# A graph layer with an expert layer behind it: selection matrices in operations of 256 columns, and the small weights loaded from another queue

## The chip, the cores and the metric

The kernel runs on one core of a Trainium2 chip. The metric is device time in microseconds (us), median of the runs. The engines are named as the profile names them: PE (TensorE), DVE (VectorE), ACT (ScalarE), POOL (GpSimd) and SP (SyncE), and PEld for PE's weight loads. PEq, ACTq, SPq and so on are the queues in which an engine issues instructions and DMAs.

## The reference

6250 nodes of 256 features, 200000 edges sorted by destination. A message-passing layer is added to `x`, then a mixture of 8 experts (top 2) is added to that. Cut to what matters:

```
h   = layernorm(x) projected by W_lin1 (64x64 blocks), times node_vec1    # (6250, 256)
w   = silu(edge_attr_8 @ fc_w0 / sqrt(8)) @ fc_w1 / 8                     # (200000, 256)
mid = products of w, h[src] (gathered rows) and edge_attr_4               # 512 values an edge
y   = segment_sum(mid, dst) / 4                                           # (6250, 512)
x   = x + c_s * (self term, W_sc) + c_x * (y @ W_lin2) * node_vec1
t   = layernorm(x);  x = x + t + sum over e of top2(softmax(router t))_e * (gelu(t w1_e + b1_e) w2_e + b2_e)
```

## The kernel before, in words

There are two stages, each an `nc.Block` in which every engine has its own program written out by hand; semaphores order them.

**Stage 1** makes `h` for 49 tiles of 128 nodes, in 25 pairs of tiles p = 0..24. `x` is loaded in eight pieces. DVE takes the statistics of a piece and writes normalized pairs to `xn` (three buffers, L371); PE transposes a pair into `tps` (L322, two buffers); ACT copies it out to `X_all` (L285); PE multiplies it by `wlin_s` into `lin_ps` (L315); ACT copies that to `hrow` (`h_of`, L276, four buffers); SP stores `hrow` to `h_table` in HBM (L214). The copy of pair p needs the store of pair p-4 to have landed. ACT's program also issues the loads of the small weights (`wsc_s`, `wl2` at its start, L259 to L262; the router, the biases, `fc0_s`, `fc1_s` behind pair 6, L289 to L295), waits for all eleven behind pair 14 and scales `wsc_s` and `wl2` with four multiplications (L298 to L301). SP's program also issues six loads behind pair 8 (L216 to L221) and seven behind pair 12 (L142 to L152). When all engines have ended stage 1, stage 2 begins.

**Stage 2** walks 98 groups g of 2048 edges. A group has four steps q = 0..3 of four tiles of 128 edges, so there are 392 steps. Four groups are a block (r = g % 4 is the group's place in it); one block yields about 256 finished nodes, a chunk, which the later groups take through the self term, the norm, the router and the eight experts in between the steps. In each step:

- POOL gathers four times 128 rows of `h_table` by `src_s` into `xs` (L771, 1564 gathers in all, two groups of buffers; before a step it waits until `mid` of eight steps earlier is made);
- PE makes `w_ps` (`second_layer`, L940; two buffers);
- DVE makes `sel` of the step (`select`, L1155): for each edge and each of 4 factors of `edge_attr_4`, 32 columns of `eq` (one compare a group, L1145) times the factor, so 16 x 32 = 512 columns; then `mid` (`messages`, L643 to L645), three products of `w_ps` and `xs`;
- PE sums `mid` by `sel` into `y_ps` (`sum_up`, L651 and L653).

PE's order of a group is: w_ps of q, something of a chunk (an expert's two layers L517 to L519 and L560, or `to_yT` L474, `bias_mms` L509 and so on), then the sum of step q-1. DVE's order is `eq`, then for each q: `sel`, `mid`, something of a chunk. In a group with r = 3 this is the router (`choose`, L608 to L627, some 20 small operations in a row) between `mid` of q = 2 and `sel` of q = 3; PE's first sum in the next group needs that last `mid`.

The step as DVE's program has it:

```
select(g, v, half, r, i, 0)
messages(g, v, k, 0)
```

Of the kernel before, what the change touches and what calls it, by code (L numbers as in the profile page):

```python
# [11 lines left out]
ALU = mybir.AluOpType  # L12
# [3 lines left out]
P = 128  # L16
N, E = 6250, 200000
MUL, NB, RN = 64, 8, 64
# [3 lines left out]
SUBS, QS = 4, 4  # L22
# [8 lines left out]
RANKS = P // SUBS  # L31
# [12 lines left out]
C_S = float(np.float32(np.sin(np.pi / 8.0)))  # L44
C_X = float(np.float32(np.cos(np.pi / 8.0)))
INV_M = 1.0 / np.sqrt(MUL)
OUT_SCALE = float(C_X / np.sqrt(2 * MUL) / np.sqrt(16.0) / np.sqrt(RN))
INV_SQRT3 = float(1.0 / np.sqrt(3.0))
# [49 lines left out]
def gnn_moe(nc, x, z, zt, src, dst, dst_nat, firsts, bases, sh, e8, wlin, wsc, fc0, fc1, w_l20, w_l21,  # L98
# [5 lines left out]
    with ExitStack() as whole:  # L104
        def sb(name, shape, dt=F32, ctx=whole):
            return ctx.enter_context(nc.sbuf_tensor(name, shape, dt))
# [8 lines left out]
        wl2 = sb("wl2", [P, 2, MUL])  # L115
        wsc_s = sb("wsc_s", [P, 2, P])
        router_s = sb("router_s", [P, 2, NE])
        b1_s = sb("b1_s", [P, NE, 2])
        b2_s = sb("b2_s", [NE, D])
        fc0_s = sb("fc0_s", [48, P])  # L120
        fc1_s = sb("fc1_s", [P, D])
# [7 lines left out]
        sh_s = [sb(f"sh_s{k}", [P, BLK * GT, 4]) for k in range(2)]  # L129
# [11 lines left out]
        def load_src(sp, b, half):  # L141
            sp.dma_start(src_s[half][:, :], src[bass.ds(b, 1), :, :].rearrange("b p t -> (b p) t")).then_inc(src_in[half], 16)  # L142
# [14 lines left out]
        with ExitStack() as cx, ExitStack() as c1:  # L157
# [4 lines left out]
            def sem(name):  # L162
                return c1.enter_context(nc.semaphore(name))
# [26 lines left out]
            w_in, wl_in, z_in, dst_in, base_in = sem("w_in"), sem("wl_in"), sem("z_in"), sem("dst_in"), sem("base_in")  # L190
# [9 lines left out]
            def pair_tiles(p):  # L200
                return min(CT, NT - CT * p)
# [4 lines left out]
            with nc.Block() as block:  # L206
                @block.sync
                def _(sp):
                    sp.dma_start(dst_a[:, :], bass.AP(dst_nat.tensor, 0, [[GROUP, NG], [1, GROUP + 1]])).then_inc(dst_in, 16)
                    sp.dma_start(base_i[:, :, :], firsts).then_inc(dst_in, 16)  # L210
                    for p in range(PAIRS):
                        u, n = p % 4, pair_tiles(p)
                        sp.wait_ge(h_ready, p + 1)
                        sp.dma_start(h_table.rearrange("(t p) d -> p t d", p=P)[:, CT * p:CT * p + n, :], hrow[u][:, 0:n, :]).then_inc(h_out[u], 16)  # L214
                        if p == PAIRS // 3:
                            sp.dma_start(dst_i[:, :], dst[:, 0:NG * GT]).then_inc(base_in, 16)  # L216
                            sp.dma_start(base_b[:, :, :].rearrange("p g j -> p (g j)"),
                                         bases.rearrange("j g -> (j g)")[None, 0:NG * SUBS].to_broadcast((P, NG * SUBS))).then_inc(base_in, 16)
                            for j in range(SUBS):
                                sp.dma_start(ncol_i[j * RANKS:(j + 1) * RANKS, :],  # L220
                                             bases[SUBS + j:SUBS + j + 1, :].to_broadcast((RANKS, NG))).then_inc(base_in, 16)  # L221
                        if p == PAIRS // 2:
                            for k in range(2):
                                load_src(sp, k, k)
                                load_sh(sp, k, k)
                                load_e8(sp, k, k)
                            load_z(sp, 0)
                    for u in range(4):
                        sp.wait_ge(h_out[u], 16 * len(range(u, PAIRS, 4)))
# [25 lines left out]
                @block.scalar  # L255
                def _(act):
                    act.dma_start(zcol[:, :], zt).then_inc(z_in, 16)
                    act.dma_start(wlin_s[:, :, :], wlin).then_inc(w_in, 16)
                    act.dma_start(wsc_s[:, :, :], wsc).then_inc(wl_in, 16)  # L259
                    act.dma_start(wl2[:, 0, :], w_l20).then_inc(wl_in, 16)  # L260
                    for h in range(2):
                        act.dma_start(wl2[(1 - h) * MUL:(2 - h) * MUL, 1, :], w_l21[h * MUL:(h + 1) * MUL, :]).then_inc(wl_in, 16)  # L262
                    act.wait_ge(w_in, 16)
                    act.mul(wlin_s[:, :, :], wlin_s[:, :, :], float(INV_M)).then_inc(w_scaled, 1)
                    act.wait_ge(const_ready, 1)

                    def deviation(c):
                        a, b = LOADS[c]
                        act.wait_ge(var_ready, c + 1)
                        act.activation(std[:, a:b], mv[:, a:b, 1], ACT.Sqrt, bias=eps_col[:, 0:1]).then_inc(std_ready, 1)  # L270

                    def h_of(p):
                        u, n = p % 4, pair_tiles(p)
                        act.wait_ge(lin_ready, p + 1)
                        since(act, h_out[u], 16 * (p // 4))
                        act.copy(hrow[u][:, 0:n, :], lin_ps[p % 2][:, 0:n, :]).then_inc(h_ready, 1)  # L276
                    deviation(0)
                    done = 1
                    for p in range(PAIRS):
                        n = pair_tiles(p)  # L280
                        while done < len(LOADS) and done <= load_of(CT * p + n - 1) + 1:
                            deviation(done)
                            done += 1
                        act.wait_ge(tr_ready, p + 1)
                        act.copy(X_all[:, CT * p:CT * p + n, :], tps[p % 2][:, 0:n, :]).then_inc(xnT_ready, 1)  # L285
                        if p > 0:
                            h_of(p - 1)
                        if p == 6:
                            act.dma_start(router_s[:, :, :], router_t).then_inc(wl_in, 16)  # L289
                            act.dma_start(b1_s[:, :, :], b1).then_inc(wl_in, 16)  # L290
                            act.dma_start(b2_s[:, :], b2).then_inc(wl_in, 16)
                            for h in range(2):
                                act.dma_start(fc0_s[32 * h:32 * h + 2 * NB, :], fc0).then_inc(wl_in, 16)
                            for h in range(2):
                                act.dma_start(fc1_s[h * RN:(h + 1) * RN, :], fc1).then_inc(wl_in, 16)  # L295
                        if p == 14:
                            act.wait_ge(wl_in, 16 * 11)
                            act.mul(wsc_s[:, :, :], wsc_s[:, :, :], float(INV_M * C_S))  # L298
                            act.mul(wl2[0:MUL, 0, :], wl2[0:MUL, 0, :], OUT_SCALE)
                            act.mul(wl2[MUL:P, 0, :], wl2[MUL:P, 0, :], OUT_SCALE * INV_SQRT3)  # L300
                            act.mul(wl2[:, 1, :], wl2[:, 1, :], OUT_SCALE)  # L301
                    h_of(PAIRS - 1)


                @block.tensor
# [77 lines left out]
        with ExitStack() as c2:  # L383
# [3 lines left out]
            def sem(name):  # L387
# [9 lines left out]
            eq = s2("eq", [P, GT, RANKS])  # L397
            sel = [s2(f"sel{v}", [P, GT, 4, RANKS]) for v in range(2)]
# [34 lines left out]
            hid_mm, silu_done, w_mm, eq_done, sel_done, mid_done, y_mm, part_done = (  # L433
                sem("hid_mm"), sem("silu_done"), sem("w_mm"), sem("eq_done"), sem("sel_done"), sem("mid_done"), sem("y_mm"), sem("part_done"))
# [230 lines left out]
            with nc.Block() as block:  # L665
# [474 lines left out]
                def _(dve):  # L1140
                    bad = dve.value_load(flag[0:1, 0:1], min_val=0, max_val=1)
                    with dve.If(bad == 0):
# [5 lines left out]
                        def select(g, v, half, r, i, q):  # L1148
                            if q == 0:
                                dve.wait_ge(eq_done, g + 1)  # L1150
                                if r == 0:
                                    dve.wait_ge(sh_in[half], 16 * i + 16)
                            since(dve, y_mm, 4 * g + q - 7)
                            at = r * GT + q * SUBS
                            dve.tensor_tensor(sel[v][:, q * SUBS:(q + 1) * SUBS, :, :], eq[:, q * SUBS:(q + 1) * SUBS, None, :].to_broadcast((P, SUBS, 4, RANKS)),  # L1155
                                              sh_s[half][:, at:at + SUBS, :, None].to_broadcast((P, SUBS, 4, RANKS)), ALU.mult).then_inc(sel_done, 1)

                        def messages(g, v, k, q):
                            dve.wait_ge(w_mm, 4 * g + q + 1)
# [116 lines left out]
                    with dve.Else():  # L1276
# [4 lines left out]
                        with dve.Fori(0, NGP * GT) as s:  # L1281
# [10 lines left out]
                            for c in range(4):  # L1292
                                last = dve.tensor_scalar(sel[0][:, c, :, :], same.rearrange("p (a r) -> p a r", a=4), sh_s[0][:, 0, c:c + 1], None, ALU.mult)
# [10 lines left out]
                        with dve.Fori(0, NC) as c:  # L1304
                            for t in range(CT):
                                last = dve.tensor_scalar(S[:, t * P:(t + 1) * P], ident[:, :], zcol[:, bass.ds(CT * c + t, 1)], None, ALU.mult)
# [96 lines left out]
```

## Time and profile before

| | |
|---|---|
| median of 3 runs | 2169.38 us (2169.12, 2169.38, 2175.26) |
| the profiled execution | 2175.11 us, its span 2173.4 us |
| busy share of the span | PE 94%, DVE 78%, POOL 71%, PEld 70%, ACT 34% |
| mean granted clock of PE | 0.975 of full speed |
| stage 1 | 0 to about 63 us |
| gathers on POOL | from 65.2 us to 2083.6 us |

The profile is of one execution; busy time is what an engine spent in instructions, issue and semaphores left out. A busy PE is not PE at its peak. Shares are means over both stages and over the end, in which only the last two chunks are left.

### The profile page before, as it was taken

To read this page: it belongs to the slowest core of one execution; us is meant where nothing else is said; L and a number is where in the kernel's file an instruction comes from. 1 tells how busy PE (TensorE), PEld (TensorE's weight loads), DVE (VectorE), ACT (ScalarE), POOL (GpSimd) and SP (SyncE) were. 2 spreads that over 40 slices of the span, in tenths; PEclk is the share of its full clock that TensorE was granted. 3 is DMA by queue.
4 is the path that set the end of the run, shared out by engine and by line. 5 is a ranking of instruction groups with operands and counts; after the bars stand their busy time and mean duration, and the time that the engine had idled before them with its cause. 6 is when DMAs were issued, how large, how long until landed. Compare 5 with 4: busy or idle time off the path is not lost.

```text
span 2173.4 us, 57105 instructions
## 1 busy us (share of the span) xinstructions
PE 2036.0 (94%) x22533; PEld 1514.8 (70%) x22533; DVE 1688.2 (78%) x3246; ACT 741.3 (34%) x1078; POOL 1552.2 (71%) x1588
## 2 busy tenths in 40 slices
PE   6677899999999999999999999999999999999998
PEld 5345677777677677677677677677677677677777
DVE  7467777877877877877877877887877877877863
ACT  5111333333333332342342342342432433423332
POOL 1677777777777777777777777777777777777720
PEclk9768999999999999999999999999999999999999
DMA  8745444443444444434434434434434434434410
GB/s 260 246 127 163 122 119 113 126 120 112 127 115 117 126 118 115 126 111 123 127 111 124 125 114 122 123 109 126 125 110 127 124 111 125 125 110 126 119 55 9
DMA packets 124404, 267.91 MB, mean 123 GB/s; under 512 B 35718, under 2 KB 61742, under 8 KB 123918
## 3 DMA queue, kind: packets, MB, share of 16 engines
q0 software_dynamic: 76768, 211.52, 33.7%
q1 hardware_dynamic: 42688, 45.70, 6.9%
q10 hardware_dynamic: 4688, 7.08, 0.9%
q8 instruction: 181, 2.97, 0.6%
q14 instruction: 79, 0.65, 0.1%
HBM read 244.77 MB, written 19.40 MB: 122 GB/s over the span
## 4 chain that ended last, share of the span: by engine, by line
PE 52%; POOL 21%; issue 11%; DVE 9%; ACT 3%; DVEq 0%; DMA 0%; POOLq 0%; ACTq 0%
POOL xs L771 21%; PE w_ps L940 10%; PE e_ps L560 9%; PE y_ps L653 7%; PE y_ps L651 6%; PE pair L474 5%; PE pair L517 4%; PE pair L518 3%; PE pair L519 3%; DVE mid L645 2%; PE pair L930 2%; DVE mid L644 2%; PE pair L486 1%; PE pair L482 1%; ACT L798 1%
## 5 line engine op out<-in xcount | busy, mean ns | idle before, releaser
L771 POOL DMA_INDIRECT xs<-h_table,src_s x1564 | 1542.2, 986 | 529.3 <-issue 517.4
L643 DVE TENSOR_TENSOR mid<-w_ps,xs 128x512 f32<-128x512 f32 x392 | 269.8, 688 | 323.4 <-PE w_ps L940 205.4
L940 PE MATMUL w_ps<-fc_s,hid 64*128 64x256 f32 x3136 | 456.6, 411 | 1.1 <-ACT hid L798 1.1
L560 PE MATMUL e_ps<-w_s,g_s 128*128 128x256 f32 x1568 | 394.4, 394 | 2.9 <-DVE X L634 2.2
L645 DVE TENSOR_TENSOR mid<-w_ps,xs 128x768 f32<-128x768 f32 x392 | 371.8, 948 | 0.0
L644 DVE TENSOR_TENSOR mid<-w_ps,xs 128x768 f32<-128x768 f32 x392 | 371.6, 948 | 0.0
L560 PEld LDWEIGHTS e_ps<-w_s,g_s 128*128 128x128 f32 x1568 | 285.6, 192 | 119.9 <-issue 87.3
L940 PEld LDWEIGHTS w_ps<-fc_s,hid 64*128 64x128 f32 x3136 | 276.1, 190 | 120.6 <-issue 88.1
L653 PE MATMUL y_ps<-mid,sel 128*32 128x128 f32 x9408 | 334.9, 276 | 0.0
L651 PE MATMUL y_ps<-mid,sel 128*32 128x256 f32 x3136 | 254.9, 397 | 79.4 <-DVE mid L645 67.0
L653 PEld LDWEIGHTS y_ps<-mid,sel 128*32 128x32 f32 x9408 | 277.8, 112 | 70.8 <-issue 4.6
L803 ACT COPY part<-y_ps 128x512 f32<-128x512 f32 x98 | 57.4, 586 | 740.0 <-PE y_ps L653 729.8
L1155 DVE TENSOR_TENSOR sel<-eq,sh_s 128x512 f32<-128x512 f32 x392 | 269.2, 687 | 11.5 <-DVE eq L1145 2.3
L517 PE MATMUL pair<-t_hi,w_hi 128*128 128x256 f32 (+1 forms) x800 | 245.1, 306 | 13.6 <-ACT hid L798 13.6
L565 ACT ACTIVATE g_s<-pair,b_s 128x256 f32<-128x256 f32 (+1 forms) x400 | 166.4, 467 | 198.8 <-PE pair L519 198.4
L518 PE MATMUL pair<-t_lo,w_hi 128*128 128x256 f32 (+1 forms) x800 | 226.0, 282 | 0.0
L519 PE MATMUL pair<-t_hi,w_lo 128*128 128x256 f32 (+1 forms) x800 | 225.6, 282 | 0.0
L634 DVE SCALAR_TENSOR_TENSOR X<-e_ps,comb,X 128x256 f32<-128x256 f32 x384 | 167.1, 477 | 73.9 <-PE e_ps L560 70.5
L517 PEld LDWEIGHTS pair<-t_hi,w_hi 128*128 128x128 f32 x800 | 152.2, 190 | 56.6 <-issue 23.7
L651 PEld LDWEIGHTS y_ps<-mid,sel 128*32 128x32 f32 x3136 | 62.2, 108 | 175.6 <-DVE mid L645 95.3
L518 PEld LDWEIGHTS pair<-t_lo,w_hi 128*128 128x128 f32 x800 | 152.7, 191 | 0.2
L519 PEld LDWEIGHTS pair<-t_hi,w_lo 128*128 128x128 f32 x800 | 152.4, 191 | 0.0
(121 smaller groups left out, 1707.2 us busy)
## 6 DMA issues: line engine op xcount, KB each, us to landing
xs<-h_table,src_s POOLq DMA_INDIRECT x1564
xnT<-xnT_d SPq DMA_DIRECT2D x25, 256.0 KB
e_s<-in_e SPq DMA_DIRECT2D x196, 32.0 KB
h_table<-hrow SPq DMA_DIRECT2D x24, 256.0 KB, 3.3
xnT_d<-X_all ACTq DMA_DIRECT2D x4, 1536.0 KB
X<-in_x SPq DMA_DIRECT2D x24, 256.0 KB, 3.0
out<-X SPq DMA_DIRECT2D x24, 256.0 KB, 2.4
X_all<-in_x POOLq DMA_DIRECT2D x6, 896.0 KB, 12.3
```

The source lines that it names most:

```text
L517: pe.matmul(h_ps[:, m, 0:n], w_high, t_hi[k][:, b, 0:n], start=(b == 0), stop=False)
L518: pe.matmul(h_ps[:, m, 0:n], w_high, t_lo[k][:, b, 0:n], start=False, stop=False)
L519: last = pe.matmul(h_ps[:, m, 0:n], w_low, t_hi[k][:, b, 0:n], start=False, stop=(b == 1))
L560: last = pe.matmul(e_ps[:, t, :], g_s[e % 2][:, m, t * P:(t + 1) * P], w2_s[:, e, m, :], start=(m == 0), stop=(m == 1))
L643: dve.tensor_tensor(mk[:, :, 0:8:7, :], wk[:, :, 0:2, :], x_rows[:, :, None, 0:MUL].to_broadcast((P, n, 2, MUL)), ALU.mult)
L644: dve.tensor_tensor(mk[:, :, 1:4, :], wk[:, :, 2, None, :].to_broadcast((P, n, 3, MUL)), vec, ALU.mult)
L645: return dve.tensor_tensor(mk[:, :, 4:7, :], wk[:, :, 3, None, :].to_broadcast((P, n, 3, MUL)), vec, ALU.mult)
L651: return pe.matmul(to[:, 0:8:2, :], lhs, m[:, 0:D], start=first, stop=False, skip_group_check=True)
L653: return pe.matmul(to[:, 1:2 * c + 2:2 * c, :], lhs, moving, start=False, stop=False, skip_group_check=True)
L771: pool.indirect_dma_start(xs[v][:, q, pos, :], None, h_table, bass.IndirectOffsetOnAxis(ap=src_s[half][:, r * GT + q * SUBS + pos:r * GT + ...
L940: last = pe.matmul(w_ps[q % 2][:, par, h, :], hid[v][at, h, q * P:(q + 1) * P], fc1_s[at, :], start=True, stop=True)
L1155: dve.tensor_tensor(sel[v][:, q * SUBS:(q + 1) * SUBS, :, :], eq[:, q * SUBS:(q + 1) * SUBS, None, :].to_broadcast((P, SUBS, 4, RANKS)), s ...
```

## The change

Two things. First, the eleven loads of small weights leave ACT's program and are issued by SP, seven behind the store of pair 2 and four behind that of pair 4; the wait for them and the four multiplications move from behind pair 14 to behind the last pair. Second, `select` makes a step's `sel` in two operations of 256 columns in place of one of 512; the second one signals.

```diff
@@ SP, stage 1, in the loop over pairs
                         sp.dma_start(h_table...[:, CT * p:CT * p + n, :], hrow[u][:, 0:n, :]).then_inc(h_out[u], 16)
+                        if p == 2:
+                            sp.dma_start(wsc_s[:, :, :], wsc).then_inc(wl_in, 16)
+                            sp.dma_start(wl2[:, 0, :], w_l20).then_inc(wl_in, 16)
+                            for h in range(2):
+                                sp.dma_start(wl2[(1 - h) * MUL:(2 - h) * MUL, 1, :], w_l21[h * MUL:(h + 1) * MUL, :]).then_inc(wl_in, 16)
+                            sp.dma_start(router_s[:, :, :], router_t).then_inc(wl_in, 16)
+                            sp.dma_start(b1_s[:, :, :], b1).then_inc(wl_in, 16)
+                            sp.dma_start(b2_s[:, :], b2).then_inc(wl_in, 16)
+                        if p == 4:
+                            for h in range(2):
+                                sp.dma_start(fc0_s[32 * h:32 * h + 2 * NB, :], fc0).then_inc(wl_in, 16)
+                            for h in range(2):
+                                sp.dma_start(fc1_s[h * RN:(h + 1) * RN, :], fc1).then_inc(wl_in, 16)
@@ ACT, stage 1
                     act.dma_start(wlin_s[:, :, :], wlin).then_inc(w_in, 16)
-                    act.dma_start(wsc_s[:, :, :], wsc).then_inc(wl_in, 16)
-                    act.dma_start(wl2[:, 0, :], w_l20).then_inc(wl_in, 16)
-                    for h in range(2):
-                        act.dma_start(wl2[(1 - h) * MUL:(2 - h) * MUL, 1, :], w_l21[h * MUL:(h + 1) * MUL, :]).then_inc(wl_in, 16)
...
-                        if p == 6:
-                            act.dma_start(router_s[:, :, :], router_t).then_inc(wl_in, 16)
-                            act.dma_start(b1_s[:, :, :], b1).then_inc(wl_in, 16)
-                            act.dma_start(b2_s[:, :], b2).then_inc(wl_in, 16)
-                            for h in range(2):
-                                act.dma_start(fc0_s[32 * h:32 * h + 2 * NB, :], fc0).then_inc(wl_in, 16)
-                            for h in range(2):
-                                act.dma_start(fc1_s[h * RN:(h + 1) * RN, :], fc1).then_inc(wl_in, 16)
-                        if p == 14:
-                            act.wait_ge(wl_in, 16 * 11)
-                            act.mul(wsc_s ...); act.mul(wl2 ...) x3
                     h_of(PAIRS - 1)
+                    act.wait_ge(wl_in, 16 * 11)
+                    act.mul(wsc_s ...); act.mul(wl2 ...) x3
@@ DVE, stage 2, select
-                            dve.tensor_tensor(sel[v][:, q * SUBS:(q + 1) * SUBS, :, :], eq[:, q * SUBS:(q + 1) * SUBS, None, :].to_broadcast((P, SUBS, 4, RANKS)),
-                                              sh_s[half][:, at:at + SUBS, :, None].to_broadcast((P, SUBS, 4, RANKS)), ALU.mult).then_inc(sel_done, 1)
+                            n = SUBS // 2
+                            for a in (0, n):
+                                t = q * SUBS + a
+                                last = dve.tensor_tensor(sel[v][:, t:t + n, :, :], eq[:, t:t + n, None, :].to_broadcast((P, n, 4, RANKS)),
+                                                         sh_s[half][:, at + a:at + a + n, :, None].to_broadcast((P, n, 4, RANKS)), ALU.mult)
+                            last.then_inc(sel_done, 1)
```

On DVE, at the start of each group of stage 2 (the first one here), before:

```order
L1145 TENSOR_TENSOR eq<-riota,rank 128x512
L1155 TENSOR_TENSOR sel<-eq,sh_s 128x512
L643 TENSOR_TENSOR mid<-w_ps,xs 128x4x2x64
L644 TENSOR_TENSOR mid<-w_ps,xs 128x4x192
L645 TENSOR_TENSOR mid<-w_ps,xs 128x4x192
```

and now:

```order
L1145 TENSOR_TENSOR eq<-riota,rank 128x512
L1158 TENSOR_TENSOR sel<-eq,sh_s 128x256 x2
L643 TENSOR_TENSOR mid<-w_ps,xs 128x4x2x64
L644 TENSOR_TENSOR mid<-w_ps,xs 128x4x192
L645 TENSOR_TENSOR mid<-w_ps,xs 128x4x192
```

Nothing stands between the two halves, and nothing else on DVE moves. On ACT in stage 1, around pair 6, before (`std` is the square root for a later piece):

```order
L276 COPY hrow<-lin_ps 128x512
L289 DMA router_s<-in_router_t 128x16
L290 DMA b_s<-in_b 128x16
L291 DMA b_s<-in_b 8x256
L293 DMA fc_s<-in_fc 16x128 x2
L295 DMA fc_s<-in_fc 64x256 x2
L270 ACTIVATE std<-mv,eps_col 128x7
```

The loads are gone from there; the end of ACT's stage 1 now reads (the file has shifted by nine lines, so `h_of` is L285 and the copy to `X_all` is L294):

```order
L294 COPY X_all<-tps 128x256
L285 COPY hrow<-lin_ps 128x512
L285 COPY hrow<-lin_ps 128x256
L299 ACTIVATE wsc_s<-wsc_s 128x256
L300 ACTIVATE wl<-wl 64x64
L301 ACTIVATE wl<-wl 64x64
L302 ACTIVATE wl<-wl 128x64
```

The four multiplications stand behind the last copies, where before they stood between the copies of pairs 13 and 15. On SP in stage 1, before:

```order
L210 DMA base_i<-in_firsts 98x8
L214 DMA h_table<-hrow 128x2x256 x9
L216 DMA dst_i<-in_dst 128x1568
L217 DMA base_b<-in_bases 128x392
L220 DMA ncol_i<-in_bases 32x98 x4
```

and now:

```order
L214 DMA h_table<-hrow 128x2x256 x3
L216 DMA wsc_s<-in_wsc 128x256
L217 DMA wl<-in_w_l 128x64
L219 DMA wl<-in_w_l 64x64 x2
L220 DMA router_s<-in_router_t 128x16
L221 DMA b_s<-in_b 128x16
L222 DMA b_s<-in_b 8x256
L214 DMA h_table<-hrow 128x2x256 x2
L225 DMA fc_s<-in_fc 16x128 x2
L227 DMA fc_s<-in_fc 64x256 x2
L214 DMA h_table<-hrow 128x2x256 x4
```

The stores of pairs 3 and 4 now stand behind seven loads, and those from pair 5 on behind eleven; all else on SP keeps its order.

## Rows read from the trace of the kernel before

**Rows 1.** The page: span, and the chain that ended last, by engine.

```profile
span 2173.4 us, 57105 instructions
...
PE 52%; POOL 21%; issue 11%; DVE 9%; ACT 3%; DVEq 0%; DMA 0%; POOLq 0%; ACTq 0%
```

**Rows 2.** Gathers, whole run: min/median/max ns, first/last start; page group; POOL's waits.

```profile
L771 POOL DMA_INDIRECT xs<-h_table,src_s x1564: 942/946/1446, 65.2 to 2082.6; - x196
...
L771 POOL DMA_INDIRECT xs<-h_table,src_s x1564 | 1542.2, 986 | 529.3 <-issue 517.4
...
POOL xs L771 <- DVE mid L645: 11.9, 39, 0.3
```

**Rows 3.** Timelines of POOL and DVE: start us, us, instruction, [idle before].

```profile
986.48 1.38 POOL L771 DMA_INDIRECT xs<-h_table,src_s  x1 [0.30 <-issue]
...
1063.32 0.95 POOL L771 DMA_INDIRECT xs<-h_table,src_s  x1 [0.30 <-issue]
...
986.34 0.69 DVE L1155 TENSOR_TENSOR sel<-eq,sh_s 128x512 f32<-128x512 f32 x1
986.95 0.68 DVE L643 TENSOR_TENSOR mid<-w_ps,xs 128x512 f32<-128x512 f32 x1
...
1063.54 0.69 DVE L1155 TENSOR_TENSOR sel<-eq,sh_s 128x512 f32<-128x512 f32 x1
```

**Rows 4.** The same timelines at six short operations in a row.

```profile
590.32 1.39 DVE L1171 SCALAR_TENSOR_TENSOR S<-jota,ncol,zrow 128x32 f32<-128x32 f32 x6
...
590.84 1.03 POOL L771 DMA_INDIRECT xs<-h_table,src_s  x1 [0.30 <-issue]
```

**Rows 5.** The page's groups of DVE: count | busy us, mean ns | idle before.

```profile
L643 DVE TENSOR_TENSOR mid<-w_ps,xs 128x512 f32<-128x512 f32 x392 | 269.8, 688 | 323.4 <-PE w_ps L940 205.4
...
L645 DVE TENSOR_TENSOR mid<-w_ps,xs 128x768 f32<-128x768 f32 x392 | 371.8, 948 | 0.0
...
L1155 DVE TENSOR_TENSOR sel<-eq,sh_s 128x512 f32<-128x512 f32 x392 | 269.2, 687 | 11.5 <-DVE eq L1145 2.3
```

**Rows 6.** PE's timeline, one line once a block: first, two neighbours, twenty-third.

```profile
256.39 1.13 PE L509 MATMUL pair<-b_s,combT 8*128 8x256 f32 x4
...
669.34 1.13 PE L509 MATMUL pair<-b_s,combT 8*128 8x256 f32 x4
...
751.07 1.13 PE L509 MATMUL pair<-b_s,combT 8*128 8x256 f32 x4
...
2067.70 1.12 PE L509 MATMUL pair<-b_s,combT 8*128 8x256 f32 x4
```

**Rows 7.** Waits, 250 to 2084 us (total, times, longest); PE's timeline; windows (clock third-last).

```profile
DVE mid L643 <- DMA xs<-h_table,src_s: 41.6, 36, 3.1
...
PE y_ps L651 <- DVE mid L645: 32.0, 25, 1.4
...
819.69 0.64 PE L651 MATMUL y_ps<-mid,sel 128*32 128x256 f32 x8 [1.37 <-DVE mid L645]
...
820.00:824.00 4.00, 4.00 (x40) 2.44 (x33) 3.88 (x7) 2.24 (x3) 3.26 (x3) 0.72 0.56 156
824.00:828.00 4.00, 4.00 (x24) 3.08 (x23) 1.95 (x4) 1.94 (x2) 3.18 (x3) 0.86 0.32 88
```

**Rows 8.** Timelines of stage 1 on ACT, DVE and SP; the page's DMA issues.

```profile
32.40 0.30 ACT L270 ACTIVATE std<-mv,eps_col 128x7 f32<-128x7 f32 x1 [2.89 <-issue]
...
45.86 0.42 ACT L298 ACTIVATE wsc_s<-wsc_s 128x256 f32<-128x256 f32 x1
...
36.20 0.74 DVE L371 TENSOR_SCALAR xn<-X_all,mv,rz 128x256 f32<-128x256 f32 x2 [1.26 <-PE tps L322]
37.83 0.74 DVE L371 TENSOR_SCALAR xn<-X_all,mv,rz 128x256 f32<-128x256 f32 x2 [0.89 <-PE tps L322]
...
48.69 12.76 SPq L214 DMA_DIRECT2D h_table<-hrow  x12
...
h_table<-hrow SPq DMA_DIRECT2D x24, 256.0 KB, 3.3
```

More of the change, by code:

```diff
@@ L287, in _ @@
                             h_of(p - 1)
-                        if p == 6:
-                            act.dma_start(router_s[:, :, :], router_t).then_inc(wl_in, 16)
-                            act.dma_start(b1_s[:, :, :], b1).then_inc(wl_in, 16)
-                            act.dma_start(b2_s[:, :], b2).then_inc(wl_in, 16)
-                            for h in range(2):
-                                act.dma_start(fc0_s[32 * h:32 * h + 2 * NB, :], fc0).then_inc(wl_in, 16)
-                            for h in range(2):
-                                act.dma_start(fc1_s[h * RN:(h + 1) * RN, :], fc1).then_inc(wl_in, 16)
-                        if p == 14:
-                            act.wait_ge(wl_in, 16 * 11)
[L298 to L301, printed above, removed]
-                    h_of(PAIRS - 1)
+                    h_of(PAIRS - 1)
+                    act.wait_ge(wl_in, 16 * 11)
+                    act.mul(wsc_s[:, :, :], wsc_s[:, :, :], float(INV_M * C_S))
+                    act.mul(wl2[0:MUL, 0, :], wl2[0:MUL, 0, :], OUT_SCALE)
+                    act.mul(wl2[MUL:P, 0, :], wl2[MUL:P, 0, :], OUT_SCALE * INV_SQRT3)
+                    act.mul(wl2[:, 1, :], wl2[:, 1, :], OUT_SCALE)
                 @block.tensor
```

## The prediction

> **What bounds the kernel now.** I read the page first, then the chain of waits, then each engine's timeline. The page's chain gives PE half of the span and POOL with its issue time a third [rows 1]; PE is busy for 94% of it. That looks like a kernel bound by PE. The rows of POOL say something else. Its gathers run without a break from 65.2 us to 2083.6 us (the last starts at 2082.6), and the only idle time between two of them is the usual 0.30 us; the 39 pauses that are put down to DVE are no longer than that [rows 2]. So POOL never waits for a buffer, although it may only run eight steps ahead. DVE, on the other hand, waits for gathered rows 36 times, 41.6 us in all [rows 7]. Whoever never waits, and is waited for, sets the pace: POOL, with PE and DVE close behind.
>
> POOL's pace is 1563 starts in 2082.6 - 65.2 = 2017.4 us, or 1.291 us a gather and 82.6 us a block of 64. An undisturbed gather takes 0.946 us (the median) and the pause 0.30, 1.25 us in all or 80.0 us a block. The mean is 986 ns, so 1564 x 0.040 = 63 us of the run are gathers that took longer [rows 2]. What stretches them stands in rows 3: the gather that starts 0.14 us after a `sel` takes 1.38 us. The `sel` ends 0.55 us after that gather's start and the gather is 0.43 us late, so it goes on when `sel` ends: lateness is end of `sel` less start of gather less 0.12. A `sel` that starts 0.22 us inside a gather does nothing to it (0.95 us), and isn't slowed either (0.69 us). A `sel` therefore holds gathers that start in a stretch of 0.69 - 0.12 = 0.57 us, by 0.285 us on average. If starts fall anywhere in 1.25 us, that is 0.57 x 0.285 / 1.25 = 0.130 us for each `sel`; with `eq`, an operation of the same size with two SBUF inputs, (392 + 98) x 0.130 = 64 us. The trace has 63: these operations account for all of it.
>
> The Trainium skill (SBUF — State Buffer, "Who interferes with whom") says that a DVE instruction with two SBUF inputs contends with a GpSimd instruction that reads SBUF. The stretched gather agrees (0.43 us). It also says that whoever starts first holds the port for its whole instruction; by that a `sel` starting inside a gather would stand until the gather's end, and the row at 1063.54 shows that it doesn't. That rule is the last rival below.
>
> How fast could PE and DVE go if POOL didn't hold them? PE's bias product of L509 comes once a block. Its first and twenty-third are (2067.70 - 256.39) / 22 = 82.33 us apart on average; two neighbours with no long wait for rows between them are 751.07 - 669.34 = 81.73 us apart [rows 6]. So the followers are 0.60 us a block, 22 x 0.60 = 13.2 us, above their own pace. That is the ceiling of what faster gathers can give here, much less than POOL's 63 us.
>
> **The change, part by part.** *Halves of `sel`.* No row has a 128x256 product from SBUF. From 768 to 512 columns an operation loses 948 - 688 = 260 ns [rows 5], so a half takes about 687 - 260 = 427 ns. Successive operations start 0.61 us apart where one takes 0.69 [rows 3], an overlap of 0.08; the second half starts 0.345 us behind the first, and `sel` takes 0.69 us of DVE's time in place of 0.605: 0.085 us more, 392 times, 33 us.
>
> Each half holds gathers over 0.43 - 0.12 = 0.31 us by 0.155 on average: 784 x 0.31 x 0.155 / 1.25 = 30 us, with `eq` (13 us) 43 in place of 64. POOL gains 21 us, if a gather gets in between the halves, which overlap by 0.08 us. The nearest rows are six short operations in a row with two SBUF inputs, the same overlap between them: a gather that starts 0.52 us into their 1.39 is late by 0.08 us, not by 0.75 [rows 4]. It gets in; I take 21 us. The other end, that it doesn't, is a rival.
>
> POOL's block then takes 82.6 - 64 x 21 / 1564 = 81.7 us, just the followers' own 81.73. Of the 13.2 us, 1.7 belong to a fall of the clock (below). Of the 11.5 left I give 2 to waits that remain, as two paces that are equal on average still meet: **-9.5 us** (0 to -11.5). In the first stretch, 65 to 250 us, the followers have half-empty groups and POOL is alone in front; some 143 gathers at 0.0134 us less: **-2** (0 to -2.5).
>
> The 33 us on DVE lie mostly beside waits: before `mid` DVE idles 323 us, 205 of it for PE [rows 5]. They count where PE waits for DVE. From 250 us on that is 25 times `mid`, 32.0 us [rows 7], nearly once a block, at the last step behind the router; one `sel` stands in that run, behind the last wait for PE. 24 x 0.085 = **+2** (0, if gathers pushed aside hold the run less, to 5, if a gather slips between the halves and holds the second by 0.1 us). If the cover elsewhere were gone, all 33 would count.
>
> The Trainium skill (VectorE: DVE Perf Modes, "The TRN2 errata") speaks against halves: a Vector operation from SBUF pays a fixed cost each time, and tiles of 512 elements or more are advised. By its cycle figure of 58 at 0.96 GHz, an estimate from that page, the second half would cost 0.06 us and the term on the path 1.4 us in place of 2; the rows' 0.085 is used.
>
> *The weights.* ACT's seven issues behind pair 6 held it for 2.89 us, and DVE then waited 1.26 + 0.89 = 2.15 us for transposes that wait for ACT; the four multiplications took about 1 us between copies [rows 8]. Both go: at most 2.15 + 1 = 3.2 us of stage 1's chain. Behind the last copy the multiplications lie beside the last store, whose kind takes 3.3 us to land. SP pays instead: at 2.89 / 7 = 0.41 us an issue, seven loads hold the store of pair 3 by 2.9 us, and the copy of pair 7 needs it. Pairs follow each other in 1.06 us (twelve stores in 12.76) to 1.63 (DVE, 36.20 to 37.83), so four pairs leave 4.2 to 6.5 us less 3.3 for landing, 0.9 to 3.2 us of room: ACT waits 0 to 2.0 us there, in place of 2.9. The four behind pair 4 (1.6 us) follow the same backlog. Bounds 0 to -4; I take **-3**, as the wait is at a copy that PE needs later than the one that was held.
>
> **Sum.** 2175.1 (span 2173.4 and 1.7 around it) - 9.5 - 2 + 2 - 3 = **2162.6 us**. The profiled run is the slow end of the three; the median is 2169.4. The other two have probably met fewer of the same waits, but the followers' pace under them is the same, so I don't scale: 0.31% under the median. About 0.3% (6.5 us) is what a measurement tells from no change, so this is on the edge.
>
> **Rivals.**
> - *More than summed*: no wait for rows is left (-2), DVE's cost is hidden (-2), stage 1 gives 4: 2157.6.
> - *No net effect*: a gather that is let go earlier meets the next `sel` or `eq` instead, so that POOL's pace stays above the followers', and SP's late stores give back stage 1. Speaking for it: phases of POOL and DVE aren't free, since each holds the other. 2169 to 2172.
> - *PE's clock* (the other side). At 819.69 PE had waited 1.37 us for `mid`, and the granted clock was 0.72 and 0.86 over the next two stretches of 4 us, part of them at the lower of its two levels (1.2 of 2.4 GHz): 4 x (0.28 + 0.14) = 1.7 us lost [rows 7]. Most of the 25 waits there, 1.28 us on average, were followed by none. They grow by 0.085 us. From 8 of some 24 blocks on, 2162.6 + 8 x 1.7 = 2176 is slower than the median by 0.3%; all of them 2203. The Trainium skill (TensorE: Matmul & The Clock Gate, "Part 1: The HAM clock gate") has the clock set by how busy PE has lately been, which fits this row.
> - *The port isn't let go between the halves*: a pair then holds over 0.345 + 0.43 - 0.12 = 0.655 us: 392 x 0.655 x 0.33 / 1.25 = 67, with `eq` 80 us, 17 more than now: 2175.1 + 17 - 3 = 2189. Rows 4 speak against it.
> - *DVE's 33 us aren't hidden*: half of them on the path give 2162.6 - 2 + 16 = 2177, all 2194. DVE's idle time before `mid` speaks against it.
> - *A gather holds DVE to its end* (the skill's rule above): with 0.95 of each 1.25 us taken by gathers, 392 more starts would each lose 0.76 x 0.47 = 0.36 us, 140 us on DVE; even a third of it on the path gives 2209. The row at 1063.54 speaks against it.
>
> **How the numbers follow.** The sum's case 0.42 (2156 to 2169; 0.27 of it under 2162.9, where faster begins), more than summed 0.13, no net effect 0.20, clock 0.11 (0.06 of it past 2175.9), port 0.05, DVE 0.06, whole gather 0.03. Faster 0.40, same 0.15 + 0.20 + 0.05 = 0.40, slower 0.20. The range 2153 to 2179 takes in the first three, most of the clock's and the light end of DVE's.
>
> **What the profile will show.** Right: `sel` in 784 operations of about 0.43 us starting 0.345 apart; mean of a gather near 0.973 us (43 / 1564 above 0.946), longest near 1.4 (`eq`); the last gather starting some 24 us earlier, at about 2058; blocks of L509 near 81.8 us; DVE's 41.6 us of waits for rows below 15; no 2.89 us pause on ACT, gathers starting about 62 us. Wrong: a mean gather above 0.986 (port); DVE's idle time before `mid` gone and PE's waits for `mid` above 45 us (DVE); more 4 us windows below 0.9 after 250 us (clock); ACT waiting over 2 us for a store near pair 7 (SP).

## The result and the profile after

The changed kernel takes **2152.19 us** (median of 6 runs, 2150.95 to 2156.44); the kernel before, beside it on the same chip, 2171.16 us. The ratio is 0.9907, with a 95% interval of 0.989 to 0.9923: 0.9% faster. The forecast of 2162.6 us saw a gain of less than half of that, as likely as none (0.40 each); the result lies just under its range of 2153 to 2179.

The profiled execution took 2150.95 us. The page's span, chain and groups, and the gathers over the whole run (as in [rows 1, 2, 5]):

```profile
span 2149.2 us, 57497 instructions
...
PE 70%; DVE 13%; issue 5%; POOL 5%; ACT 3%; DVEq 0%; POOLq 0%; ACTq 0%; DMA 0%
...
L771 POOL DMA_INDIRECT xs<-h_table,src_s x1564 | 1515.1, 969 | 527.0 <-issue 520.3
L643 DVE TENSOR_TENSOR mid<-w_ps,xs 128x512 f32<-128x512 f32 x392 | 269.5, 687 | 282.1 <-PE w_ps L940 248.7
...
L1158 DVE TENSOR_TENSOR sel<-eq,sh_s 128x256 f32<-128x256 f32 x784 | 295.7, 418 | 11.5 <-DVE eq L1145 1.6
...
L771 POOL DMA_INDIRECT xs<-h_table,src_s x1564: 942/946/1445, 62.8 to 2053.0; - x196
```

POOL's share of the chain fell from 21% to 5%, PE's rose from 52% to 70%: the bound has moved to PE and DVE. The gathers are 27 us shorter in sum, and the last starts at 2053.0, not 2082.6.

The waits of PE and DVE from 250 to 2063 us (total, times, longest), and PE's L509 at its first, two neighbours and the twenty-third (as in [rows 6, 7]):

```profile
PE y_ps L651 <- DVE mid L645: 27.7, 22, 1.4
...
DVE mid L643 <- PE w_ps L940: 225.2, 152, 3.5
DVE X L634 <- PE e_ps L560: 47.9, 22, 2.2
DVE mv L577 <- DVE st L572: 3.5, 22, 0.2
```

```profile
248.93 1.13 PE L509 MATMUL pair<-b_s,combT 8*128 8x256 f32 x4
...
657.11 1.13 PE L509 MATMUL pair<-b_s,combT 8*128 8x256 f32 x4
...
738.74 1.13 PE L509 MATMUL pair<-b_s,combT 8*128 8x256 f32 x4
...
2046.49 1.13 PE L509 MATMUL pair<-b_s,combT 8*128 8x256 f32 x4
```

The line "DVE mid L643 <- DMA xs" is gone: DVE waits for no rows at all in this stretch, where before it did 36 times (and 16 more that are put down to "issue", 36.6 us). A block takes (2046.49 - 248.93) / 22 = 81.71 us in place of 82.33. Over the same stretch the granted clock is full (us, busy by engine, clock third-last):

```profile
250.00:2046.00 1796.00, 1755.07 (x19927) 1306.72 (x19928) 1489.32 (x3079) 643.11 (x902) 1366.25 (x1411) 1.00 0.42 121
```

Between the two profiled executions lie 2175.11 - 2150.95 = 24.16 us. L509 cuts them in three: before its first row 256.39 - 248.93 = 7.5; the 22 blocks 1811.31 - 1797.56 = 13.7; behind the twenty-third 107.41 - 104.46 = 3.0 (counted to the end of the execution). The medians lie only 19 us apart, so some 5 us of the 24 belong to these two executions and not to the change.

Two timelines show the mechanism at a single gather (start, us, instruction), POOL first, then DVE:

```profile
648.85 1.07 POOL L771 DMA_INDIRECT xs<-h_table,src_s  x1 [0.30 <-issue]
...
697.56 0.98 POOL L771 DMA_INDIRECT xs<-h_table,src_s  x1 [0.30 <-issue]
```

```profile
648.36 0.75 DVE L1158 TENSOR_TENSOR sel<-eq,sh_s 128x256 f32<-128x256 f32 x2
...
697.30 0.75 DVE L1158 TENSOR_TENSOR sel<-eq,sh_s 128x256 f32<-128x256 f32 x2
```

The gather at 697.56 starts 0.26 us into a pair of halves and is late by 0.03 us; in the kernel before, the gathers at that offset were late by about 0.30. It gets in between the halves. The one at 648.85 meets the second half, 0.49 us into the pair, and is late by 0.12: end of the pair (0.75) less 0.49 less 0.12 is 0.14, the rule of [rows 3] with a shorter hold.

### The profile page after: what moved, and what is told of

Same layout as the page of the kernel before. It is cut to its first block, busy times and chain, and to the rows that moved or that the text cites. A ratio compares the mean times of both kernels' runs of the same rounds, so it can differ in the third digit from the quotient of the medians.

```text
span 2149.2 us, 57497 instructions
## 1 busy us (share of the span) xinstructions
PE 2025.3 (94%) x22533; PEld 1509.1 (70%) x22533; DVE 1716.5 (80%) x3638; ACT 741.1 (34%) x1078; POOL 1525.0 (71%) x1588
## 4 chain that ended last, share of the span: by engine, by line
PE 70%; DVE 13%; issue 5%; POOL 5%; ACT 3%; DVEq 0%; POOLq 0%; ACTq 0%; DMA 0%
PE w_ps L940 14%; PE e_ps L560 13%; PE y_ps L653 9%; PE y_ps L651 8%; PE pair L474 6%; POOL xs L771 5%; PE pair L517 4%; PE pair L930 3%; PE pair L518 3%; PE pair L519 3%; DVE mid L644 3%; DVE mid L645 3%; PE pair L486 2%; ACT L798 1%; PE pair L482 1%
## 5 line engine op out<-in xcount | busy, mean ns | idle before, releaser
L771 POOL DMA_INDIRECT xs<-h_table,src_s x1564 | 1515.1, 969 | 527.0 <-issue 520.3
L643 DVE TENSOR_TENSOR mid<-w_ps,xs 128x512 f32<-128x512 f32 x392 | 269.5, 687 | 282.1 <-PE w_ps L940 248.7
L1158 DVE TENSOR_TENSOR sel<-eq,sh_s 128x256 f32<-128x256 f32 x784 | 295.7, 418 | 11.5 <-DVE eq L1145 1.6
L634 DVE SCALAR_TENSOR_TENSOR X<-e_ps,comb,X 128x256 f32<-128x256 f32 x384 | 166.6, 475 | 72.7 <-PE e_ps L560 68.9
```

Source lines behind the costliest of these rows:

```text
L643: dve.tensor_tensor(mk[:, :, 0:8:7, :], wk[:, :, 0:2, :], x_rows[:, :, None, 0:MUL].to_broadcast((P, n, 2, MUL)), ALU.mult)
L771: pool.indirect_dma_start(xs[v][:, q, pos, :], None, h_table, bass.IndirectOffsetOnAxis(ap=src_s[half][:, r * GT + q * SUBS + pos:r * GT + ...
L1158: last = dve.tensor_tensor(sel[v][:, t:t + n, :, :], eq[:, t:t + n, None, :].to_broadcast((P, n, 4, RANKS)), sh_s[half][:, at + a:at + a + ...
```

## The experiments

All times are medians beside runs of the kernel before on the same chip, the ratio to it with its 95% interval. "Pace" is the mean distance of L509's first and twenty-third row.

**1 and 2: either half of the change alone.** `e1` has the loads and multiplications moved, `sel` whole; `e2` has `sel` in halves, the loads where they were.

```diff
@@ e1: the parts of the change on SP and ACT
+                        if p == 2:
+                            sp.dma_start(wsc_s[:, :, :], wsc).then_inc(wl_in, 16)
...
-                        if p == 14:
-                            act.wait_ge(wl_in, 16 * 11)
@@ e2: the part of the change in select
-                            dve.tensor_tensor(sel[v][:, q * SUBS:(q + 1) * SUBS, :, :], ...).then_inc(sel_done, 1)
+                            for a in (0, n):
+                                last = dve.tensor_tensor(sel[v][:, t:t + n, :, :], ...)
```

> The loads moved to SP, sel in one operation of 512 columns. Theory (gathers held by sel set the pace): the first gather starts at 62.8 us as in the change, a gather takes 0.986 us on average as before, PE's L509 comes every 82.3 us, and the time is 2 to 3 us under that of before, ratio about 0.999. Rival (stage 1 carries the gain): ratio 0.992 or less.

> sel in halves, the loads as before. Theory: the first gather starts at 65.2 us, a gather takes about 0.969 us, L509 comes every 81.7 us, PE's waits for mid as in the change, and the time is 16 to 22 us under that of before, ratio 0.990 to 0.9925. Rival (stage 1 carries the gain): ratio 0.998 or more.

Measured: `e1` 2173.2 us, 0.9994 [0.998, 1.0008], pace 82.44; `e2` 2153.02 us, 0.9905 [0.9885, 0.9925], pace 81.68. The first gather starts at 63.6 us in both (65.2 in the kernel before, 62.8 with both parts), though `e2` has the stage 1 of the kernel before; so profiles differ there by 1.6 us of themselves, and what the loads give can't be told from it. By the times the halves carry the gain. For the loads alone the interval runs from 4 us faster to 2 us slower: no gain is shown, and a small one isn't excluded.

**3: is it the number of operations or the length of the hold?** `sel` in two operations of 496 and 16 columns, all else as in the change.

```diff
+ for a, b in ((0, RANKS - 1), (RANKS - 1, RANKS)):
+     last = dve.tensor_tensor(sel[v][..., a:b], eq[..., a:b]..., sh_s...)
```

> As the change, but sel in operations of 496 and 16 columns: the same number of operations and about the same time on DVE, and nearly the hold of one of 512. Theory: a sel holds gathers by (0.55 x 0.275 + 0.055 x 0.03) / 1.25 = 0.122 us, so a gather takes 0.984 to 0.986 us, and the time is only 2 to 5 us under that of before, ratio 0.998 to 0.999. Rival (two operations help DVE or PE in some other way, whatever their sizes): as the change, ratio 0.991.

Measured: 2177.43 us, 1.0015 [1.0004, 1.0026]; pace 82.53. DVE's operations, and its waits from 250 to 2084 us:

```profile
L1156 DVE TENSOR_TENSOR sel<-eq,sh_s 128x496 f32<-128x496 f32 x392 | 262.2, 669 | 11.5 <-DVE eq L1145 2.3
L1156 DVE TENSOR_TENSOR sel<-eq,sh_s 128x16 f32<-128x16 f32 x392 | 71.1, 181 | 0.0
...
DVE mid L643 <- issue: 38.1, 18, 3.1
DVE mid L643 <- DMA xs<-h_table,src_s: 30.6, 30, 3.4
```

As many instructions as the change, and no gain (2 to 5 us were expected; it is slightly slower): the mean gather is 988 ns and DVE waits for rows as before. (Where DVE waits for several semaphores, part of the waits for rows is put down to "issue".) It is the length of one hold that counts.

**4: shorter still.** Four operations of 128 columns.

```diff
-n = SUBS // 2
-for a in (0, n):
+n = SUBS // 4
+for a in range(SUBS):
```

> As the change, but sel in four operations of 128 columns. Theory: holds of 0.18 us, 1568 x 0.177 x 0.088 / 1.25 = 20 us, with eq 33, so a gather takes 0.967 us or less; but the followers already run at their own pace in the change, and DVE's 0.17 us more a sel lengthens PE's wait behind the router from 1.26 to about 1.43 us: 24 x 0.17 = 4 us slower than the change, ratio to before 0.992 to 0.994, more if PE's clock falls after these waits. Rival (POOL still sets the pace after the change): faster than the change by 5 to 10 us, ratio 0.987.

Measured: 2162.14 us, 0.9946 [0.9927, 0.9965]; mean gather 978 ns, longest 1587; pace 82.15. Some two fifths of the gain are lost. The time alone is near what was expected (the interval takes in 0.994), but not for the reason given: the gathers did not get shorter than with halves but longer (978 ns, where 967 or less was expected), and DVE waits for rows again (19 times, 16.1 us from 250 to 2070 us). POOL's timeline at two gathers that start 0.12 and 0.13 us into a run of four, and DVE's:

```profile
619.28 1.58 POOL L771 DMA_INDIRECT xs<-h_table,src_s  x1 [0.30 <-issue]
...
737.78 0.97 POOL L771 DMA_INDIRECT xs<-h_table,src_s  x1 [0.30 <-DVE mid L645]
```

```profile
619.16 0.89 DVE L1158 TENSOR_TENSOR sel<-eq,sh_s 128x128 f32<-128x128 f32 x4
...
737.65 0.89 DVE L1158 TENSOR_TENSOR sel<-eq,sh_s 128x128 f32<-128x128 f32 x4
```

One gets in behind the first piece (the second, late by 0.02 us), the other is held to the end of all four (0.63). Of the 176 gathers that start in the first 0.5 us of a run of four, 60 are held to its end; with halves, in the change, it is 1 of the 127 that start in the first 0.31 us of a pair. Why quarters so often shut a gather out wasn't settled.

**5 and 6: the followers' own pace.** Every fourth gather is left out from the third group on, in the kernel before (`e5`) and in the change (`e6`), so that POOL is out of the way.

```diff
-if isinstance(g, int) and g * GROUP + WINDOW_AT[pos] * WIN >= E:
+if pos == SUBS - 1 and not (isinstance(g, int) and g < 2):
     continue
...
-dve.wait_ge(xs_in[v][q], 64 * k + 64 if full else ...)
+dve.wait_ge(xs_in[v][q], 48 * k + 64)
```

> The kernel before, but from the third group on POOL leaves out every fourth gather of a step (those edges are then multiplied with rows of an earlier group), so that a block has 48 gathers and POOL, at some 62 us a block, can't set the pace. Theory (POOL paced the kernel before): L509 comes every 81.5 to 81.7 us in place of 82.3 with sel whole, and the time falls by 13 to 20 us. Rival (sel itself, or another wait of DVE or PE, was the bound): the pace stays at 82.3 us.

> The change with the same gathers left out. Theory (the change is bound by PE and DVE, no longer by POOL): L509 comes every 81.6 to 81.7 us as in the change, 0.05 to 0.15 us slower than with sel whole and as few gathers (the price of the second operation on the path), and the time is within 8 us of the change's. Rival (POOL still sets the change's pace): 1 us a block faster than the change, 20 us or more.

Measured: `e5` 2135.86 us, 0.9821 [0.9793, 0.985], pace 81.82; `e6` 2128.17 us, 0.9787 [0.9759, 0.9816], pace 81.63. L509's first and twenty-third row in `e5`, then in `e6`, and the waits of POOL and PE in `e6` from 250 to 2040 us:

```profile
227.18 1.13 PE L509 MATMUL pair<-b_s,combT 8*128 8x256 f32 x4
...
2027.12 1.13 PE L509 MATMUL pair<-b_s,combT 8*128 8x256 f32 x4
```

```profile
224.49 1.12 PE L509 MATMUL pair<-b_s,combT 8*128 8x256 f32 x4
...
2020.38 1.13 PE L509 MATMUL pair<-b_s,combT 8*128 8x256 f32 x4
```

```profile
POOL xs L771 <- DVE mid L645: 485.2, 201, 5.3
...
PE y_ps L651 <- DVE mid L645: 25.9, 22, 1.2
```

POOL now waits for buffers for 485 us, so the followers set the pace: 81.63 us. The change runs at 81.71, only 0.08 a block above it. With POOL away the halves are also no slower than the whole `sel` (81.82), where 0.05 to 0.15 us more was expected: what DVE's 392 more operations cost the path is made up elsewhere (below). The totals fall by 39 and 46 us, more than was expected (13 to 20 for `e5`, 8 at most under the change for `e6`), since in the first 250 us, where POOL leads, fewer gathers bring the first L509 24 to 29 us earlier; so it is the pace that tells here, and not the total.

**7 and 8: two ways on.** `e7` also makes `eq` in halves; `e8` puts the router behind the last `mid` of its group, to shorten PE's wait for that `mid`.

```diff
@@ e7, compare
-                            dve.tensor_tensor(eq[:, :, :], ..., ALU.is_equal).then_inc(eq_done, 1)
+                            m = GT // 2
+                            for a in range(0, GT, m):
+                                last = dve.tensor_tensor(eq[:, a:a + m, :], ..., ALU.is_equal)
+                            last.then_inc(eq_done, 1)
@@ e8, DVE's loop
-                            if r == 3 and exists(cA):
-                                router(cA, kA)
                             select(g, v, half, r, i, 3)
                             messages(g, v, k, 3)
+                            if r == 3 and exists(cA):
+                                router(cA, kA)
```

> The change, with eq in two operations of 256 columns as well. Theory: eq's holds fall from about 13 to 7 us, a gather takes about 0.965 us, POOL ends some 5 us earlier, and the time is the same as the change's, since its followers set the pace: ratio to before 0.989 to 0.992. Rival (POOL still sets the pace): 5 us faster than the change.

> The change, with the router's small operations on DVE moved behind the products of the last step of their group, so that PE's sum doesn't wait for them. Theory: PE's 22 waits of 1.26 us for mid behind the router go, the followers could run a block in about 80.5 us, and POOL sets the pace again at 64 x (0.969 + 0.304) = 81.5 us a block: only 3 to 8 us faster than the change, with DVE waiting for rows again. If POOL weren't close behind: 25 us faster, no waits for rows.

Measured: `e7` 2165.91 us, 0.9962 [0.9943, 0.9982]; `e8` 2170.57 us, 0.9981 [0.9967, 0.9995]. Both lose most of the gain, though gathers are as short as hoped (965 and 972 ns). In `e8` PE's wait for `mid` falls to 14.8 us, and a wait of 23.6 us for an expert's result on DVE (L634) takes its place. And in both DVE stands still in front of `eq`, at nine places one loop of its program (eight groups) apart. DVE's timeline at one of them, `e7` and then `e8`:

```profile
564.39 0.76 DVE L1147 TENSOR_TENSOR eq<-riota,rank 128x256 f32<-128x256 f32 x2 [2.87 <-issue]
```

```profile
566.60 0.69 DVE L1145 TENSOR_TENSOR eq<-riota,rank 128x512 f32<-128x512 f32 x1 [2.37 <-issue]
```

In the kernel before, the same wait is 0.28 to 0.68 us, in the change below 0.15 (in `e2`, with the same program behind stage 1, 0.44 and 0.22 at two of the nine places). It waits for no semaphore that the profile shows. The records of DMA packets show one thing that goes with it: on q14, one of the two queues of the kind "instruction", a packet of 8 KB starts 1.85 to 2.25 us before the `eq` behind each of these waits, in the kernel before, `e7` and `e8` (and `e9` below) alike. In the change one starts 2.06 to 2.16 us before that `eq` as well, but DVE is still busy then. So DVE probably stands there until instructions have come; no run tests that.

**9 and 10: what makes that wait.** `e9` is the change with `eq` in 480 and 32 columns, `e10` the kernel before with `eq` in halves.

```diff
@@ e9, compare (e10 the same with (0, GT // 2), (GT // 2, GT))
-                            dve.tensor_tensor(eq[:, :, :], ..., ALU.is_equal).then_inc(eq_done, 1)
+                            for a, b in ((0, GT - 1), (GT - 1, GT)):
+                                last = dve.tensor_tensor(eq[:, a:b, :], ..., ALU.is_equal)
+                            last.then_inc(eq_done, 1)
```

> The change, with eq made in two operations of 480 and 32 columns (the same number of DVE instructions as with eq in halves, but the long hold kept). If DVE's waits of 2.07 to 3.27 us before eq, and the time that the halves of eq lost, go with the extra instruction in the program of the loop, they are here too: nine waits above 2 us, falls of the granted clock behind some of them, about 2165 us. Rival: they go with the halves themselves (gathers let in at another place, POOL further ahead): then the waits are below 0.3 us as in the change, the mean gather is 0.969 us and the time 2152 to 2156. DVE's router run (choose) should read 4.05 us in the first case and 3.82 in the second.

> The kernel before, with eq alone in halves (98 more DVE operations, sel whole, loads where they were). By the length of the hold POOL gains 98 x (0.130 - 0.076) = 5 us: the mean gather goes from 0.986 to about 0.983 and the pace of L509 from 82.33 to about 82.1, some 5 us faster than before, if the wait of DVE before eq at the head of its loop stays as before (0.28 to 0.68 us, nine times). Rival: an extra instruction in front of the first sel makes this wait longer by itself, as with the halves of eq in the change (2.07 to 3.27): then the time is no better than before, 2171 to 2185, with falls of the clock.

Measured: `e9` 2169.11 us, 0.9983 [0.9969, 0.9997]; `e10` 2176.8 us, 1.0016 [1.0003, 1.003]. The waits of PE and DVE in `e9` from 250 to 2090 us:

```profile
PE y_ps L651 <- DVE mid L645: 40.7, 30, 1.6
...
DVE eq L1146 <- issue: 26.6, 9, 3.2
```

Nine waits of 2.38 to 3.25 us stand there with the long hold kept, so the halves of `eq` don't cause them. The router run, from the start of its first operation to the next `sel`, is on average 4.05 us long in `e7` and `e9` alike, 3.93 in the kernel before, `e1` and `e5`, 3.75 to 3.82 in the change, `e2`, `e3`, `e6` and `e10`, 3.86 in `e4`. It goes more with DVE's program than with the gathers: `e5` and `e6` have as few of them, and `e5` has before's 3.93, `e6` 3.75. (With the same program behind stage 1, the change and `e2` still differ by 0.04.) In `e9` it also makes PE's wait longer, and the clock falls behind one of those. PE's timeline, and windows of 4 us (clock third-last):

```profile
901.97 0.64 PE L651 MATMUL y_ps<-mid,sel 128*32 128x256 f32 x8 [1.62 <-DVE mid L645]
...
900.00:904.00 4.00, 2.38 (x40) 0.97 0.46 129
904.00:908.00 4.00, 4.00 (x10) 0.50 0.45 133
908.00:912.00 4.00, 4.00 (x22) 0.68 0.39 111
```

The clock falls more as well. What its falls take (one less the granted clock, summed from 250 to 2046 us) comes to 11.9, 8.5 and 10.2 us in `e7`, `e8` and `e9`, and to nothing in the change. But it is 8.5 us in `e10` too, without such waits; so how much of the loss is the waits' and how much the clock's can't be told.

`e10` fell between its two cases: the wait before `eq` stayed at 0.35 to 0.51 us, but the gathers gained nothing (989 ns, where 983 was expected). In sum the gathers' time above 0.946 us is 67 us there and 63 before. Those that start within an `eq` have 4.2 us of it, where it was 6.5, and those within a `sel` 57.5, where it was 53.8: what `eq` no longer holds, `sel` does.

## Why the prediction missed

The mechanism was right: POOL set the pace, `sel` held its gathers, halves let them in, and then PE and DVE bound the kernel. `e2` and `e3` show that the halves' shorter hold is the cause, `e6` that the followers are the new bound. The sizes were off, nearly all to one side. The forecast lies 12.5 us under the profiled execution of before, the one after 24.16: 6.2 us of the difference are in the 22 blocks, 3.1 in the first stretch and 3.0 in the tail; stage 1 gave 0.6 less than forecast.

- **The gathers' gain: 21 us forecast, 27 measured**, with a mean of 969 ns for 973. The forecast let the gathers' starts fall evenly, and they don't. Of the 203 that start within a pair of halves, 122 start 0.1 to 0.3 us into it, about twice the even share, and these are late by only 0.08 us on average. `eq` went the other way: it was given 13 us, and holds gathers by 6.5 us before and 13.7 after. The port let go between the halves, as rows 4 had said. POOL's pace became (2053.0 - 62.8) / 1563 x 64 = 81.5 us a block, below the followers' and not equal to them.
- **The steps that failed: "24 x 0.085 = +2" for the second operation on the path, and the 1.7 us of "a fall of the clock" that were left out of the gain.** The 22 blocks were to give -9.5 + 2 = -7.5; they gave -13.7. The first of the two makes 3.1 us of that difference, the second 3.4.
- **The second operation: +2 forecast, about -1.1 measured.** `sel` to `mid` grew from 0.615 to 0.681 us, 0.066 for the 0.085 forecast. But the router's small operations, which the forecast took as unchanged, took 0.115 us less, so that the whole run between the two `mid` fell from 9.303 to 9.252 us, about 1.1 us less in 22 blocks. Shorter small operations come with `e3` too, which has the same number of instructions and no gain, so they are not what makes the change faster in the main. Part of it can be seen: in the kernel before, DVE stands still for 0.18 or 0.28 us in front of one of these operations (L617), at one fixed place in each of the two router runs of its loop; in the change it never does. Why not stays open. The line of the kernel before, from 250 to 2084 us:

```profile
DVE top L617 <- DVE pick L616: 4.6, 20, 0.3
```

- **The clock: 0 forecast, -3.4 measured.** In the kernel before it fell twice behind waits of PE for `mid`: at 820 us [rows 7], and at 590 us, which the prediction did not count (below, clock third-last); 4 x (0.12 + 0.31) = 1.7 us more, 3.4 in all. None of it is left in the change. PE's waits for `mid` are still there, up to 1.44 us long, and why no fall follows them stays open. It does not look like the luck of one execution: the mean granted clock of whole executions is 0.979 to 0.982 in all twelve of the change and `e2`, and 0.972 to 0.979 in the 67 of the kernel before that were run beside the experiments.

```profile
590.00:594.00 4.00, 2.93 (x37) 1.40 (x38) 3.79 (x11) 0.65 (x2) 3.09 (x4) 0.88 0.43 128
594.00:598.00 4.00, 4.00 (x16) 2.82 (x16) 3.62 (x5) 3.52 (x3) 3.09 (x4) 0.69 0.48 138
```

- **The waits for rows: -9.5 forecast.** 13.7 - 1.1 - 3.4 leaves 9.2 us for them. That is a remainder, good to some 2 us (the paces of the change and of `e2` are 0.03 us a block apart, those of the kernel before and of `e1` 0.1). In the change no such wait is left after 250 us, in `e2` four of 8.1 us in all (three of them put down to "issue"). `e5` and `e6` give much the same: from before to `e5` the 22 blocks lose 11.3 us (1.7 of it clock), from `e5` to `e6` 4.1 (1.7 clock; the run between the two `mid`, shorter by 0.11 us, makes the rest), and from `e6` to the change 1.7 come back.
- **The first stretch: -2 forecast.** From the first gather to the first L509 it took 256.39 - 65.2 = 191.2 us, then 248.93 - 62.8 = 186.1: -5.1. The 147 gathers there averaged 1002 ns before and 970 after; I had used the mean gain of the whole run, and this stretch had the most to gain.
- **The tail: 0 forecast, -3.0.** The last gathers sit behind the twenty-third L509, and I cut the sum off there. In the kernel before DVE waits 2.73 us in front of a `mid` at 2070 us, where the rows come last, and PE 1.68 us for DVE at 2076; neither is there after. But only about half of the 3 us goes with the halves. From that L509 to the end of the span it takes 105.7 us before, 103.9 in `e1` (with much the same two waits), 102.7 in the change and 104.3 in `e2`. Falls of the clock behind 2090 us take 3.4, 1.8, 1.8 and 3.9 us of that, which leaves 102.3 and 102.1 with `sel` whole, 100.9 and 100.4 with halves.
- **The weights: -3 forecast.** The time of `e1` is 0.9994 of before's, good to 3 us either way, so -3 is neither shown nor excluded. ACT's pause of 2.89 us [rows 8] is gone, and the profiled execution's first gather comes 2.4 us earlier, but `e2` has 1.6 of that without any move. ACT's waits for stores later in stage 1 are much the same: 1.14, 1.04 and 1.04 us before, 1.50, 1.34 and 0.55 after.
- **The rivals.** "More than summed" came nearest, 5 us short, and had 0.13. "No net effect", with 0.20, is ruled out by the interval. PE's falls of clock, DVE's 33 us on the path and the port that isn't let go did not happen. Nor did the whole gather, whose rule the Trainium skill (SBUF — State Buffer, "Who interferes with whom") words for DVE's two-port modes, while the same section says that a `tensor_tensor` has none: the second half of the pair at 697.30 starts at 697.64, inside the gather at 697.56, and takes 0.42 us, as on average.

The Trainium skill (VectorE: DVE Perf Modes, "The TRN2 errata") put the fixed cost of one more operation at 0.06 us by its cycles, an estimate; the 0.066 us measured agrees with it better than with my 0.085. Its advice of large tiles looks at DVE alone: here DVE had room (it idles 282 us before `mid` after the change), and what its long operations cost was POOL's.

What stays open: why DVE waits at the head of its loop in `e7`, `e8` and `e9` and not in the change, beyond the packets that go with it, why the small operations and the clock did better with the change, and why quarters shut gathers out. By the parts above, some 4.5 us of the 13.7 in the blocks (1.1 and 3.4) came by ways that the prediction had not seen.

## What to carry to other kernels

- An operation that holds a shared port can cost the engine it holds up more than its own. Halving it paid here because that other engine set the pace, and its price was only what of the extra overhead lay on the path. Quartering it paid less: the other engine has to get in between the pieces.
- When an engine that sets the pace gets faster, ask for the pace of the next one with the first taken out of the way (here: fewer gathers), and take the whole difference; the waits between two nearly equal paces were all but gone here once one was 0.2 us in 82 faster. Add the stretches where it leads alone and the end. Count every fall of the clock in the stretch, too: the change has none there, which was worth 3.4 us.
- Judge a small change of a long program by its pace and by its loop heads: adding or moving a few instructions cost 12 to 17 us here (`e7`, `e8` and `e9` against the change, by their ratios to the kernel before), with waits that no semaphore explains.

## What was not expected of the hardware

- A gather slips between two operations of 256 columns (lateness 0.03 us) but often not between four of 128 (0.63 us; 60 of 176).
- DVE's wait at the head of its loop was below 0.15 us in the change, 0.28 to 0.68 in the kernel before, and 2.1 to 3.3 us in `e7`, `e8` and `e9`, which differ from the change by a few instructions.
- The same 20 small operations took 3.75 to 4.05 us on average, by the program around them.
